# Two channel norms of a conv and mixture-of-experts block on token-major rows, with q, k, v by chunk

### What is the reference?

```python
def _ln_c(v, eps=1e-06):            # over the 128 channels of (8, 128, 16, 16)
    m = jnp.mean(v, axis=1, keepdims=True)
    s = jnp.var(v, axis=1, keepdims=True)
    return (v - m) / jnp.sqrt(s + eps)
x = x + _L0_conv_ref(_ln_c(x), ...)   # q, k, v; 5x5 grouped conv; linear attention; projection
t = _to_tokens(x)                     # 2048 tokens of 128 channels
t = t + _L0_ffn_ref(_ln_t(t), ...)    # 8 experts, top 2, GELU, 512 wide
x = _from_tokens(t, x)
x = x + _L1_conv_ref(_ln_c(x), ...)   # softmax attention in each image of 256 positions
t = _to_tokens(x)
t = t + _L1_ffn_ref(_ln_t(t), ...)    # 16 experts, top 2, gated SiLU, 256 wide
return _from_tokens(t, x)
```

### What was edited?

First norm: the token-major copy of x in `xc` is scaled in place by GpSimd, turned by TensorE and copied to `xn` by VectorE. The channel-major x is no longer loaded at the start but between convolution units, since it is first read by the residual sum. The convolution waits for each of the first four maps by itself, the head copies of ScalarE come behind its roots, and the third set of heads moves wholly between convolution groups.

Second norm: TensorE turns the residual `xs` to token rows behind the last expert block, ahead of the expert sum. VectorE adds the second weighted row to it out of PSUM, ScalarE weighs the first row, and GpSimd joins them in `xs`, which is token-major from there on. Statistics are taken from `xs`; GpSimd multiplies by 1/std, TensorE turns and ScalarE copies to `xn`. q and k, then v, follow chunk by chunk. In the attention the residual comes in through a matmul with the identity in the same PSUM sum, and VectorE only adds the bias. The last sum is done on token rows and the output is stored token-major.

```diff
-            xt_load(0)
-            xt_load(1)
-            x_load(0)
-            xt_load(2)
-            x_load(1)
-            xt_load(3)
-            x_load(2)
-            x_load(3)
+            for c in range(NCH):
+                xt_load(c)
             for i, (a, b) in enumerate(TAP_PARTS):
...
                 if n >= MAPS_AHEAD:
                     u = n - MAPS_AHEAD
                     if u < LAST:
                         sp.wait_ge(conv_copied, u + 1)
                         for i in (1, 3):
                             conv_send(sp, u, i)
+                    if 2 <= u < 2 + NCH:
+                        x_load(u - 2)
             for i in range(GU):
                 sp.wait_ge(conv_copied, LAST + 1 + i)
...
+                pool.wait_ge(x_inv, c + 1)
+                pool.tensor_tensor(rows, rows, ln_r[:, 1, 4 * c:4 * c + 4].unsqueeze(2).broadcast_to([128, 4, C]),
+                                   ALU.mult).then_inc(x_scaled, 1)
             for u in range(len(UNITS)):
...
+            def join(c):
+                pool.wait_ge(y_weighed, 4 * c + 4)
+                pool.wait_ge(y_added, 4 * c + 4)
+                pool.tensor_tensor(chunk(xs, c), chunk(xc, c), chunk(ln_sq, c), ALU.add).then_inc(x_moe, 1)
+            def normalise(c):
+                inv = ln_r[:, 1, 4 * c:4 * c + 4]
+                pool.wait_ge(ln_inv, c + 1)
+                pool.tensor_tensor(chunk(xc, c).rearrange("p (t c) -> p t c", c=C),
+                                   chunk(xs, c).rearrange("p (t c) -> p t c", c=C),
+                                   inv.unsqueeze(2).broadcast_to([128, 4, C]), ALU.mult).then_inc(ln_norm, 1)
             moe_pool(0, E0)
+            for c in range(NCH + 1):
+                if c < NCH:
+                    join(c)
+                if c >= 1:
+                    normalise(c - 1)
             moe_pool(1, E1)
...
-            for c in range(NCH + 2):
-                if c < NCH:
-                    tiles = slice(4 * c, 4 * c + 4)
-                    act.wait_ge(x_aggr, 4 * c + 4)
-                    act.activation(ln_r[:, 0, tiles], x_mv[:, tiles, 1], ACT.Sqrt, bias=eps[:, 0:1]).then_inc(x_root, 1)
-                    act.wait_ge(x_inv, c + 1)
-                    if c >= 2:
-                        act.wait_ge(x_spread, c - 1)
-                    for i in range(4):
-                        act.activation(ln_diag[:, c % 2, i, :], ident[:, :], ACT.Copy,
-                                       scale=ln_r[:, 1, 4 * c + i:4 * c + i + 1]).then_inc(x_diag, 1)
-                if c >= 2:
-                    head_copy(0, c - 2)
+            for c in range(NCH):
+                tiles = slice(4 * c, 4 * c + 4)
+                act.wait_ge(x_aggr, 4 * c + 4)
+                act.activation(ln_r[:, 0, tiles], x_mv[:, tiles, 1], ACT.Sqrt, bias=eps[:, 0:1]).then_inc(x_root, 1)
+                if c == 0:
+                    act.wait_ge(wq_mm, 1)
+                    act.activation(wT[:, W_Q:W_V + 1, :], bank[7][:, 0:3 * 128].rearrange("p (j q) -> p j q", j=3),
+                                   ACT.Copy).then_inc(wq_ready, 1)
+            for c in range(NCH):
+                head_copy(0, c)
...
+            def norm_columns(c):
+                act.wait_ge(ln_turned, c + 1)
+                act.activation(chunk(xn, c), bank[4 + c % 2][:, :], ACT.Copy).then_inc(ln_out, 1)
+            def query_key_copy(c):
+                for j, (dst, b) in enumerate(((sq_q, "bq"), (sq_k, "bk"))):
+                    act.wait_ge(sq_qk_mm, 2 * c + j + 1)
+                    act.activation(chunk(dst, c), bank[6 + j][:, :], ACT.Identity, bias=vec(b)).then_inc(sq_qk_out, 1)
...
             moe_act(0, E0, NI0)
             load_table(ACT.Sqrt)
-            weigh_first(0, ln_root_of)
-            ln_root_of(NCH - 1)
+            y_load(act, 0, 1)
+            act.wait_ge(rt_weights, 1)
+            weigh_first(0, 0)
+            weigh_first(0, 1)
+            ln_root_of(0)
+            weigh_first(0, 2)
+            weigh_first(0, 3)
+            norm_columns(0)
+            ln_root_of(1)
+            query_key_copy(0)
+            ln_root_of(2)
+            norm_columns(1)
+            query_key_copy(1)
+            ln_root_of(3)
             load_table(ACT.Exp)
-            for c in range(NCH):
-                for j, (dst, b) in enumerate(((sq_q, "bq"), (sq_k, "bk"))):
-                    act.wait_ge(sq_qk_mm, 2 * c + j + 1)
-                    act.activation(chunk(dst, c), bank[4 * j + c % 2][:, :], ACT.Identity,
-                                   bias=vec(b)).then_inc(sq_qk_out, 1)
+            for c in (2, 3):
+                norm_columns(c)
+                query_key_copy(c)
             for i in range(B + 2):
...
-            def x_scale(c):
-                dve.wait_ge(x_in[c], 16)
-                dve.wait_ge(x_spread, c + 1)
-                dve.tensor_tensor(chunk(xn, c), chunk(xs, c), bank[4 + c % 3][:, :], ALU.mult).then_inc(x_norm, 1)
+            def x_columns(c):
+                dve.wait_ge(x_turned, c + 1)
+                dve.tensor_copy(chunk(xn, c), bank[4 + c % 2][:, :]).then_inc(x_norm, 1)
             x_stats_of(0)
             for c in range(NCH):
                 if c + 1 < NCH:
                     x_stats_of(c + 1)
                 x_inverse(c)
-                if c >= 1:
-                    x_scale(c - 1)
-            x_scale(NCH - 1)
+            for c in range(NCH):
+                x_columns(c)
...
             def moe_sum(r, c):
+                dve.wait_ge(y_in[c], 32 * (r + 1))
+                dve.wait_ge(y_turned, NCH * r + c + 1)
                 for i in range(4 * c, 4 * c + 4):
                     rows = slice(i * 128, (i + 1) * 128)
-                    dve.wait_ge(y_weighed, TT * r + i + 1)
-                    dve.scalar_tensor_tensor(out=xc[:, rows], in0=ln_sq[:, rows], scalar=pair_w[:, 1, i:i + 1],
-                                             in1=xc[:, rows], op0=ALU.mult, op1=ALU.add).then_inc(y_added, 1)
-            def moe_add(r, c):
-                dve.wait_ge(y_turned, NCH * r + c + 1)
-                dve.tensor_tensor(chunk(xs, c), chunk(xs, c), bank[c][:, :], ALU.add).then_inc(x_moe, 1)
+                    dve.scalar_tensor_tensor(out=ln_sq[:, rows], in0=ln_sq[:, rows], scalar=pair_w[:, 1, i:i + 1],
+                                             in1=bank[c][:, (i % 4) * 128:(i % 4 + 1) * 128],
+                                             op0=ALU.mult, op1=ALU.add).then_inc(y_added, 1)
+            def join_last(c):
+                dve.wait_ge(y_weighed, TT + 4 * c + 4)
+                dve.wait_ge(y_added, TT + 4 * c + 4)
+                dve.tensor_tensor(chunk(xs, c), chunk(xc, c), chunk(ln_sq, c), ALU.add).then_inc(x_moe, 1)
...
                 for i in range(4 * c, 4 * c + 4):
-                    dve.bn_stats(x_stat[:, i, :], bank[c][:, (i % 4) * 128:(i % 4 + 1) * 128]).then_inc(ln_stats, 1)
+                    dve.bn_stats(x_stat[:, i, :], xs[:, i * 128:(i + 1) * 128]).then_inc(ln_stats, 1)
                 for i in range(4 * c, 4 * c + 4):
                     dve.wait_ge(ln_stats, i + 1)
                     dve.bn_aggr(x_mv[:, i, :], x_stat[:, i, :]).then_inc(ln_aggr, 1)
-            def ln_diagonals(c):
-                inv = ln_r[:, 1, 4 * c:4 * c + 4]
+            def ln_inverse(c):
                 dve.wait_ge(ln_root, c + 1)
-                dve.reciprocal(inv, ln_r[:, 0, 4 * c:4 * c + 4]).then_inc(ln_inv, 1)
-                dve.wait_ge(ln_inv, 2 * c + 1)
-                if c >= 2:
-                    dve.wait_ge(ln_spread, c - 1)
-                dve.tensor_tensor(ln_diag[:, c % 2, :, :], ident[:, :].unsqueeze(1).broadcast_to([128, 4, 128]),
-                                  inv.unsqueeze(2).broadcast_to([128, 4, 128]), ALU.mult).then_inc(ln_inv, 1)
-            def ln_scale(c):
-                dve.wait_ge(ln_spread, c + 1)
-                dve.tensor_tensor(chunk(xn, c), chunk(xs, c), bank[4 + c][:, :], ALU.mult).then_inc(ln_out, 1)
+                dve.reciprocal(ln_r[:, 1, 4 * c:4 * c + 4], ln_r[:, 0, 4 * c:4 * c + 4]).then_inc(ln_inv, 1)
...
+            def value_rows(c):
+                dve.wait_ge(sq_v_mm, c + 1)
+                dve.tensor_copy(sq_vT[:, 4 * c:4 * c + 4, :],
+                                bank[c][:, :].rearrange("p (j q) -> p j q", j=4)).then_inc(sq_v_out, 1)
...
-            for c in range(NCH + 3):
+            for c in range(NCH + 2):
                 if c < NCH:
                     moe_sum(0, c)
                 if 1 <= c <= NCH:
-                    moe_add(0, c - 1)
+                    ln_stats_of(c - 1)
                 if c >= 3:
-                    ln_scale(c - 3)
-                if 2 <= c < NCH + 2:
-                    ln_diagonals(c - 2)
+                    value_rows(c - 3)
                 if 1 <= c <= NCH:
-                    ln_stats_of(c - 1)
-            for g in range(4):
-                dve.wait_ge(sq_v_mm, g + 1)
-                dve.tensor_copy(sq_vT[:, 4 * g:4 * g + 4, :],
```

(165 more changed lines are left out.)

20 lines of the change are left out of this document (7 added, 13 removed).

### What does the profiler show before the change?

The page is one execution under the profiler, slowest core; times in us unless marked ns, Lnnn a source line. Parts: engine busy times, 40 slices in busy tenths (PEclk is TensorE's granted clock), DMA queues, the critical chain, the costliest instruction groups (busy, mean ns, idle before and its releaser), DMA issues. The chain is left out here.

```text
span 447.4 us, 7906 instructions
## 1 busy us (share of the span) xinstructions
PE 348.0 (78%) x2380; PEld 297.2 (66%) x2380; DVE 220.6 (49%) x593; ACT 209.0 (47%) x550; POOL 177.9 (40%) x202
## 2 busy tenths in 40 slices
PE   3989999997947499958998278896476988887913
PEld 1359999986625398948996243775346888876902
DVE  3618555513774156615774482776821243433416
ACT  4751333333584256625662316565632465644303
POOL 3909554400034655573555000003076565554530
PEclk9999999999987889986999659999556999999775
DMA  8445554324732558110111700000311111111046
GB/s 250 189 78 103 100 98 75 49 36 76 336 102 64 193 185 297 57 53 26 37 37 41 188 2 0 0 1 0 94 49 41 43 43 36 38 42 37 32 128 183
DMA packets 34184, 38.47 MB, mean 86 GB/s; under 512 B 3680, under 2 KB 28640, under 8 KB 33376
## 3 DMA queue, kind: packets, MB, share of 16 engines
q1 hardware_dynamic: 22620, 25.79, 19.6%
q0 software_dynamic: 4096, 8.40, 6.2%
q10 hardware_dynamic: 7428, 3.77, 3.9%
HBM read 24.31 MB, written 7.34 MB: 71 GB/s over the span
## 5 line engine op out<-in xcount | busy, mean ns | idle before, releaser
L1353 PE MATMUL bank<-x_cols,w_block 128*128 x688 | 103.4, 298 | 19.1 <-ACT w_block L678 14.1
L1353 PEld LDWEIGHTS bank<-x_cols,w_block 128*128 128x128 f32 x688 | 93.3, 210 | 24.2 <-issue 24.1
L509 POOL DMA_INDIRECT x_rows<-tok,token x64 | 60.6, 947 | 66.4 <-DVE dest L960 29.4
L516 POOL DMA_INDIRECT y<-wide,dest x64 | 62.0, 968 | 50.5 <-DVE wide L1025 39.7
L1370 PE MATMUL bank<-w_down,h_cols 128*128 x500 | 75.5, 291 | 3.6 <-DVE wide L1025 3.4
L1370 PEld LDWEIGHTS bank<-w_down,h_cols 128*128 128x128 f32 x500 | 67.4, 205 | 5.6 <-issue 5.3
L1263 PE MATMUL bank<-cmap,cw 128*128 128x112 f32 (+2 forms) x480 | 57.3, 274 | 1.7 <-DMA cmap<-heads 1.7
L1263 PEld LDWEIGHTS bank<-cmap,cw 128*128 128x128 f32 x480 | 55.7, 192 | 3.5 <-DMA cmap<-heads 2.6
L678 ACT ACTIVATE w_block<-w_up 128x512 f32 x86 | 53.5, 622 | 1.1 <-issue 1.1
L321 POOL TENSOR_TENSOR cw<-taps 128x640 f32<-128x640 f32 x24 | 35.7, 1511 | 37.1 <-PE bank L1263 30.7
L1008 DVE TENSOR_TENSOR h_cols<-h_in,bank 128x256 f32<-128x256 f32 x47 | 19.8, 421 | 60.7 <-ACT h_in L695 39.1
(11 more groups left out here) (195 smaller groups left out, 518.1 us busy)
## 6 DMA issues: line engine op xcount, KB each, us to landing
w_up<-in_up_dram SPq DMA_DIRECT2D x4, 1024.0 KB
cmap<-heads SPq DMA_DIRECT2D x48, 64.0 KB
w_up<-in_w_dram SPq DMA_DIRECT2D x1, 2048.0 KB, 7.7
w_down<-in_w_dram SPq DMA_DIRECT2D x1, 2048.0 KB, 13.7
tok<-ln_sq SPq DMA_DIRECT2D x8, 256.0 KB, 2.4
w_down<-in_down_dram SPq DMA_DIRECT2D x4, 512.0 KB
wide<-y SPq DMA_DIRECT2D x8, 256.0 KB, 5.6
ln_sq<-y ACTq DMA_DIRECT2D x8, 256.0 KB, 6.3
```

Source lines behind the costliest of these rows:

```text
L509: pool.indirect_dma_start(out=x_rows[:, j % RING, :], out_offset=None, in_=tok_dram[r], in_offset=bass.IndirectOffsetOnAxis(ap=token[r][:, ...
L516: pool.indirect_dma_start(out=y_dram[r], in_=y_acc[:, s * C:(s + 1) * C], in_offset=None, out_offset=bass.IndirectOffsetOnAxis(ap=dest[r][ ...
L1353: mm = pe.matmul(bank[2 + j % UPS][:, i * 128:(i + 1) * 128], w_block[:, j % 3, i * 128:(i + 1) * 128], x_cols[:, bass.ds(place[j] & ((NB ...
```

### How fast was the old version?

| what | before |
|---|---|
| time, median of 3 runs (lowest to highest) | 449.13 us (448.42 to 452.36) |
| time of the profiled execution, its span | 449.18 us, 447.4 us |
| TensorE busy (matmuls) | 348.0 us, 78% |
| VectorE, ScalarE, GpSimd busy | 220.6, 209.0, 177.9 us |
| mean granted TensorE clock | 0.889 |
| turn of the expert sum (L1380, 32 transposes) | 8.9 us, mean 434 ns |
| GpSimd multiply 128x640 in the convolution (L321, 24) | 35.7 us, mean 1511 ns |

### What was expected?

The kernel was taken as a series of stages, each changed stretch priced by itself, with TensorE pacing convolution and attention. Start, middle with attention, and end gave 449 - 4 - 6 - 1 = 438 us, range 432 to 445.

### Faster or slower?

The kernel now needs 3.4% less time.

| | before | changed |
|---|---|---|
| time, median of 10 runs each | 449.35 us (447.47 to 452.36) | 434.35 us (432.68 to 437.37) |
| ratio, 95% interval | | 0.9664 (0.9629 to 0.9699) |
| span of the profiled execution | 447.4 us | 433.8 us |

The account below looks back on a forecast made before the run.

Parts of the forecast that it names:

- each stretch's sign: Start, middle with attention, and end were each forecast to gain: 4, 6 and 1 us net.
- The middle's forecast: First weighting to first scores: fewer turns, no diagonals or spreading matmuls, q, k, v behind each chunk; gain 9 us.
- a chunk at every 4 us: Second norm: pace by the order of each engine, putting the first scores near 273 us.
- The way to slower that I had named: In-order queues tie engines, clock stays 1.2 GHz into attention; middle costs 8 us more: 452 us; slower 0.04.
- The attention: TensorE-paced stage: residual by identity adds four 128-column passes per image, about 0.4 us, 3 us in all.
- The start: Up to and through the convolution: earlier first map load and convolution, less two moved heads; net gain 4 us.
- 5.6 expected: First convolution: start forecast near 21.5 us, against 27.06 before, waiting for one map instead of four.
- two heads in the convolution stretch: Two query heads, two 512-column passes of 0.44 us each, move into TensorE's full stretch.
- x loads out of the tokens' way: Start: dropping x loads between the token loads was counted towards a first map load near 18 us.
- The end: Behind the last weighted chunk: one turn less, gain 1 us.

Follow-up runs that it names:

- The part by itself: The kernel before with only the change's hunks for the loads, first norm, first maps and heads; 450.0 us, ratio 0.9944.
- the other kernel: The changed kernel with q, k and v behind the norm of all four chunks; 440.13 us, ratio 0.9735.

### Why was the prediction right?

The kernel took 434.35 us where 438 was forecast (range 432 to 445), 3.4% less than before. The direction, the range and each stretch's sign held; the whole gain was undersized by 4 us (11 forecast, 15 measured).

**The main cause** is the second norm: from the first weighting of expert rows to the first attention scores it took 23.45 instead of 33.15 us, 9.7 of the 13.6 us by which the profiled span shrank. Of that the shorter norm is most. With q, k and v put back behind all four chunks, the first q still came 13.4 us behind the first weighting, against 22.7 before, and the stretch was 25.2 us: 8.0 of the 9.7 us without the interleaving by chunk, which adds 1.7 (up to 2.5 against other profiles with it). About 1 us of the 9.7 only changed its place: v of the last chunk now lies behind the first scores, in the attention. From the first weighting to the second router, with both in, the gain is 7.4 us (54.0 to 46.5), of which 6.0 remain without the interleaving (47.9).

**Why the norm is shorter.** A chunk goes once round ScalarE, VectorE, TensorE or GpSimd, and the in-order queues let the next one overlap little; the round was 5.1 us and became 2.6, with TensorE mostly at 1.2 GHz in both (mean granted clock 0.63 and 0.59). Work like that which the change removed was put back, one kind at a time, in the kernel whose norm took 13.4 us: three passes of 128x512 on VectorE before each chunk's statistics made it 24.75 us (11.7 us of added work, 11.4 of added time); eight transposes per chunk behind the sum made it 20.9 (7.6 us of added work, 7.5 of added time). Work on either engine lengthens the round. VectorE's passes were paid one for one. With the transposes the agreement is chance: the first 3.7 us of them cost 2.0, and later rounds grew by 2.7 us for 1.9 us of work, because another turn stood in front of them in TensorE's queue. The two prices exceed the 9.3 us, so in the old norm turns and passes overlapped in part, and the runs do not divide the gain between them. ScalarE, which stood idle 3.65 us in front of three of the four roots in the old kernel, was not the cause by itself: with all weightings first the first q came 21.6 instead of 22.7 us behind, and the round was still 4.3 us, with VectorE busy 7.65 of 8.37 us.

**The middle's forecast** of 9 us, from a count of each engine's order, was right to 0.7 us, but not by its own count: it put a chunk at every 4 us, and the q of the four chunks began 6.1, 4.8 and 3.3 us apart. It gave the removed work and the interleaving one sum, where most is the removed work's; that the sum fits is partly luck. The clock came as said: TensorE was at 1.2 GHz from its first turn at 251.4 until about 259 us, after 8.3 us without work. Kept busy through that gap, it took 20.6 us for the stretch that takes 22.8 on the same chip, and 436.0 us in all for 438.8. This is the clock gate of the Trainium skill's page "TensorE: Matmul & The Clock Gate" (what's actually happening), by which the array falls to 1.2 GHz without work and rises under sustained work; this case's granted clock agrees, 0.50 and then 1.00. The way to slower that I had named, a cold TensorE right into the attention, did not come: the clock was back at 1.00 from 259.2 us on, behind q, k and v of the first chunk and 10 us ahead of the first scores.

**The attention** was said to cost 3 us for the residual by the identity and took 2.3 more, the moved v included. Without that v, in the kernel with q, k and v behind, it took 1.9 more (22.75 us for 20.8). The four added 128-column passes partly fill waits that TensorE had: its idle time in the attention fell from 2.0 to 0.6 us.

**The start** was said to gain 4 us net. The first convolution came 6.1 us earlier (5.6 expected), two heads in the convolution stretch took 1.7 back, and 4.4 us were left at the end of the convolution, 3.3 at the first router and 3.75 at the first weighting. The profiles spread here: the new start's first convolution began between 20.6 and 23.3 us in the seven profiles of kernels that hold it unaltered, against 27.1 and 26.6 us in the two of the old start. The part by itself took 0.9944 of the kernel before (0.9906 to 0.9981). Waiting for all four first maps started the convolution 2.5 us later and ended it 3.9 us later, the rest being the clock, at 0.60 behind the longer wait. One reason that I had given for the earlier heads, x loads out of the tokens' way, was wrong as far as it went: with these loads put back the first map load came 0.6 us later and the last convolution matmuls not at all (99.98 against 99.99 us). What is left is the first norm's own round: VectorE no longer waits for a ones-matmul with the next statistics behind it (1.71 us before), and ScalarE writes no diagonals before the head copies. This is read from the traces, no run takes either back.

**The end** gained 1.3 us for the 1 forecast. **What was missing** in the sum: 1.1 us between the second router's first matmul and the loads of the second mixture's expert rows, where the change only adds turns of the residual, and 1.4 us by which the medians differ more (15.0) than the profiled spans (13.6). The middle, the attention and the end were mis-sized by 0.7, 0.7 and 0.3 us in the same direction. The second expert stage took 126.6 to 128.9 us in all profiles, so that 1.1 us is within its spread. The unchanged first expert stage alone differed by 4.4 us between two profiles of the changed kernel (from the first gather to the row loads, 106.3 and 110.6 us), so these remainders are not put down to the change.

### What carries over to other kernels?

Where a loop over few chunks passes every engine once, busy shares do not tell its pace: write down one round, from a step to the same step of the next chunk, and count every operation on it, on whichever engine it runs, with what stands in front of it in that engine's queue. A form of the data that leaves operations out of the round (a turn, a diagonal, a spreading matmul) gains their time; a new order on one engine gained 1.1 of 9.3 us here. Before a short stage that follows a wait, idle matmuls that last until its first one (14 instead of 4, 12.2 us of them) were worth 2.2 us more.

### What did the runs show of the hardware?

- VectorE and GpSimd slowed each other. A 128x512 product of VectorE with both inputs in on-chip memory (SBUF) took 0.69 us in the kernel before, with GpSimd idle; three took 3.00 beside GpSimd's sum, and that sum 1.62 instead of 1.26 us. The Trainium skill's page "SBUF — State Buffer" (who interferes with whom) says that a VectorE instruction with two such inputs contends with a GpSimd instruction that reads that memory; the trace agrees.
- GpSimd's sum of two 128x512 tiles took 1.26 us, VectorE's 0.68 for the same sum at the end: a ratio of 1.85. The Trainium skill's page "GPSIMD Engine Reference" (elementwise) has 1.96 for 2048 columns; the trace agrees in size.
- Behind a wait of 3.48 us in front of the first convolution TensorE's granted clock was 0.60 on the mean of the next 4 us; in the other kernel, behind 0.97 us, it was 1.00.
